# A two-layer graph network on one core: a branch hint at the head of every engine loop

**Trace summary.** The page is one execution under the profiler, slowest core; times in us unless marked ns, Lnnn a source line. Parts: engine busy times, 40 slices in busy tenths (PEclk is TensorE's granted clock), DMA queues, the critical chain, the costliest instruction groups (busy, mean ns, idle before and its releaser), DMA issues. The chain is left out here.

```text
span 3651.7 us, 73093 instructions
## 1 busy us (share of the span) xinstructions
PE 2818.9 (77%) x20270; PEld 1869.5 (51%) x20270; DVE 1436.9 (39%) x4326; ACT 1246.6 (34%) x6520; POOL 1667.5 (46%) x1749
## 2 busy tenths in 40 slices
PE   8877777777777877777698878888878888788884
PEld 6644455454454555545475545544545455445442
DVE  4433333333333433334353443443444334434444
ACT  4332333323333333233242333333333333333332
POOL 3354544444444554445333444444554444444441
PEclk9977867777787777777756787777887777777876
DMA  5322222222222222222251222222222222222225
GB/s 161 93 70 59 70 64 68 64 64 63 66 68 65 76 69 68 65 62 71 74 177 56 64 61 62 61 61 61 65 63 62 61 62 61 61 61 61 63 62 155
DMA packets 226728, 264.39 MB, mean 72 GB/s; under 512 B 69464, under 2 KB 186944, under 8 KB 226566
## 3 DMA queue, kind: packets, MB, share of 16 engines
q0 software_dynamic: 85280, 156.13, 15.7%
q1 hardware_dynamic: 134854, 103.78, 9.9%
q10 hardware_dynamic: 6560, 4.10, 0.4%
HBM read 215.71 MB, written 48.09 MB: 72 GB/s over the span
## 5 line engine op out<-in xcount | busy, mean ns | idle before, releaser
L946 POOL DMA_INDIRECT G<-table,idx x1662 | 1594.4, 959 | 1720.9 <-DVE idx L1200 1218.8
L821 PE MATMUL aps<-Pr,S 128*32 128x160 f32 (+1 forms) x13296 | 1084.7, 405 | 272.8 <-issue 267.8
L821 PEld LDWEIGHTS aps<-Pr,S 128*32 128x32 f32 x13296 | 550.1, 128 | 690.5 <-issue 605.8
L1092 ACT ACTIVATE agg_sb<-aps 128x64 f32<-128x64 f32 x554 | 123.7, 223 | 1758.0 <-remote 1043.4
L810 DVE TENSOR_TENSOR Pr<-wps,G 128x384 f32<-128x384 f32 x554 | 307.2, 555 | 987.9 <-PE wps L799 412.5
L1188 DVE TENSOR_TENSOR S<-eq,meta_sb 128x384 f32<-128x384 f32 x554 | 307.9, 556 | 879.2 <-remote 727.1
L808 DVE TENSOR_TENSOR Pr<-wps,G 128x288 f32<-128x288 f32 x1385 | 549.9, 446 | 0.0
L1007 PE MATMUL tps<-ident,agg_sb 128*96 128x128 f32 (+1 forms) x554 | 197.7, 357 | 407.1 <-issue 272.7
L801 PE MATMUL wps<-tp_sb,query 64*128 64x224 f32 x1662 | 468.5, 424 | 2.8 <-issue 2.8
L799 PE MATMUL wps<-fc_sb,hid 100*128 100x192 f32 x1662 | 433.8, 410 | 10.4 <-issue 10.4
L1007 PEld LDWEIGHTS tps<-ident,agg_sb 128*96 128x96 f32 (+1 forms) x554 | 79.7, 144 | 624.6 <-issue 567.4
(11 more groups left out here) (121 smaller groups left out, 1719.2 us busy)
## 6 DMA issues: line engine op xcount, KB each, us to landing
query<-query_t SPq DMA_DIRECT2D x139, 192.0 KB
G<-table,idx POOLq DMA_INDIRECT x1662
rad<-split_d SPq DMA_DIRECT2D x417, 54.0 KB
acc<-zero POOLq DMA_DIRECT2D x40, 400.0 KB, 3.6
acc<-sums SPq DMA_DIRECT2D x554, 20.0 KB
table<-rows SPq DMA_DIRECT2D x20, 400.0 KB, 2.8
accin<-acc SPq DMA_DIRECT2D x20, 400.0 KB, 4.0
accout<-acc SPq DMA_DIRECT2D x20, 400.0 KB, 5.6
```

The source lines that it names most:

```text
L821: return nc.tensor.matmul(out_ap, s_ap, p_ap[:, cols], start=start, stop=stop, tile_position=tile)
L946: pool.indirect_dma_start(out=G[:, j, c, :], out_offset=None, in_=table[n][:, :], in_offset=bass.IndirectOffsetOnAxis(ap=idx[:, j, c:c + 1 ...
```

**Old kernel.**

| | before |
|---|---|
| median of three runs | 2458.65 us |
| span of the profiled execution | 3651.7 us |
| PE matmul busy | 2818.9 us (77%) |
| DVE, ACT, POOL busy | 1436.9, 1246.6, 1667.5 us |
| mean granted TensorE clock, profiled | 0.775 |

**Reference program.**

```python
h = jnp.maximum(_layernorm(x, axis=-1), 0.0)
x = x + _L0_gnn_ref(h, node_vec1, src, dst, edge_attr_4, edge_attr_12, ...)
h = jnp.maximum(_layernorm(x, axis=-1), 0.0)
x = x + _L1_gnn_ref(h, src, dst, edge_attr_64, edge_attr_4, ...)
# inside a layer, for every edge:
#   w = silu(edge_features @ W_fc1) @ W_fc2   (layer 0)   or   edge_query @ tp_weight   (layer 1)
#   message = w * projected[src] * edge_attr_4 ;  segment_sum(message, dst) ;  two linear maps
```

**Modification.** Every loop of this kind is opened with a flag that arms a branch hint: the first instructions of each pass, on each engine, name the place of the branch that closes the loop. The bodies, the trip counts and the semaphores stay. The loops of the other path (`Else`, which isn't taken with this input) and the loop of the zero stores keep their form.

```diff
 def rolled(eng, count, body, tail=1):
     body(0)
-    with eng.Fori(1, count - tail) as i:
+    with eng.bass.Fori(1, count - tail, engines=[eng.engine], hint_back_edge=True) as i:
         body(i)
     for i in range(count - tail, count):
         body(i)
...
-                        with sp.Fori(2, NQUAD - 3) as i:
+                        with sp.bass.Fori(2, NQUAD - 3, engines=[sp.engine], hint_back_edge=True) as i:
                             quad(i)
```

**Forecast.** The prediction took the edge phases, with PE busiest, to bound the kernel. It expected next to no gain and a hint price of 134 x 0.18 = 24 us, a quarter counted, 6 us: 2465 us, 8 times in 10 between 2435 and 2488.

**Outcome.** Change in run time: +0.27%.

The changed kernel takes 2461.5 us (median; 2460.55 to 2465.99) against 2456.3 us (2452.19 to 2459.64) of the kernel before, measured beside it: a ratio of 1.0027, interval [1.0017, 1.0037]. That is 5.2 us more by the medians, and 4.2 to 9.1 us by the interval.

A forecast was written before the change was run, and what follows sets the result against it.

The forecast's parts named there:

- an edge costs next to nothing now: Loop edges of the edge phases: PE goes on without a gap, DVE after 0.18 us; next to nothing to gain.
- at most 0.18 us for a hint: Head of each edge-phase pass: the whole DVE edge fits in 0.18 us, taken as a hint's most; 134 passes, 24 us.
- a quarter of 24 us falls on the path in the passes, 6 us: Edge-phase passes: idle time and PE's issued matmuls cover most of the hints' 24 us; a quarter, 6 us, counts.
- the slower rival: PE's sequencer itself limits the unprofiled run: all 24 us show, more at loop exits, about 2485 us; slower by over 0.3%: 0.38.
- PE is the busiest engine, and the others follow it: The two edge phases: the time lies there, PE busiest, the other engines following it through semaphores.
- ACT's 4.22 us in layer 1 are a late semaphore of PE: ACT's loop edge, layer 1: 4.22 us before its first instruction come from PE's late semaphore, which also explains DVE's 4.01 us.

**Why the prediction came true, and for which reasons it did not.**

The prediction was 2465 us with no gain expected; measured were 2461.5 us, 5.2 us more than before (4.2 to 9.1 us by the interval). The size is right. The place is not: the prediction put the price into the passes, where hardly any of it is.

**Main cause: two late jumps of SP at the ends of the edge phases.** Each edge phase ends with a jump of SP (SyncE) over the path that isn't taken, to a barrier at which the other engines already stand. In the changed kernel SP needs 2.61 us and 2.43 us from that jump to its next instruction, where the kernel before needs 0.13 us each time. The difference, 4.8 us, is nearly all of the 5.2 us measured, and at least half of what the interval allows. The passes hardly paid: POOL's gathers set their pace, and the gaps between the gathers add up to 506.2 us with the change and 505.7 us before. With each hint executed once ahead of its loop instead of in each pass, the jumps took 0.45 and 0.43 us and the kernel a ratio of 1.0005 [0.9996, 1.0014] instead of 1.0027. The two traces differ by more than the medians, 10.3 us; the largest other part, 3.5 us, is longer gathers, whose lengths also vary between kernels without hints on POOL; whether the change has a part in that stays open.

By their order in time, what SP waits for is a transfer of instructions: in the changed kernel a queue of the kind `instruction` (q14) has a record of 8192 bytes at 2419.8 us, between the jump (2418.9) and the next instruction (2421.35), while before, queues of this kind have a record of 16384 bytes at 2406.6 us and the next one at 2428.7 us, none around the jump at 2411.0. All five long jumps of SP in the traces have a record of 8192 bytes ahead of SP's next instruction, and no short one has. That SP waits for it is my reading of this order; no row names what releases SP.

**Step "an edge costs next to nothing now": right.** The closing branch takes 208 ns on PE, 56 on DVE and 45 on ACT and POOL (medians), the longest 230 ns, and in mid-phase the queues of instructions are empty, from 395 to 1169 us in layer 0 and from 1388 to 2378 us in layer 1. From a closing branch's start to the next sequencer instruction it is 158 to 320 ns (medians), at most 354 where the branch goes back. Hence no gain of microseconds was to be had; with the hint the way from DVE's closing branch to the next instruction in layer 0 is 196 ns instead of 320, and the hint takes 73 ns there itself. Even a loop body four times as long didn't change that: 2457.6 us without and 2458.3 us with the hint.

**Step "at most 0.18 us for a hint": right as a bound, though not as it was read.** The 0.18 us were DVE's idle time at an edge; from its closing branch to the next sequencer instruction alone it is 0.19 to 0.32 us (medians before), while the page of the changed kernel has DVE idle for only 2.5 us ahead of all 554 comparisons. One hint holds the stream for 58 to 89 ns where many stand in a row, 89 on PE.

**Step "a quarter of 24 us falls on the path in the passes, 6 us": the size came out by chance.** One hint per pass on PE alone measured 1.0008 [0.9993, 1.0022], which can't be told from none, and with hints on every engine the gaps between the gathers of all 134 passes grew by 0.5 us together. PE had matmuls to work off, as I had assumed: at each of its 140 hints in the changed kernel a matmul was still at work, in the median for another 290 ns. Of the 5.2 us, 4.8 are accounted for by the jumps. I had named loop exits only as an addition to the slower rival. They were the item, though at a jump some 46 us behind the loop's last edge and not at the edge itself.

**Step "PE is the busiest engine, and the others follow it": PE is the busiest, but it doesn't set the pace.** In the trace I argued from POOL waited 1218.8 us for DVE's indices, so that it looked like a follower. In the next trace of the same kernel POOL starts a gather every 1.25 us with hardly another wait, 831 of them in each layer's 1040 us, and PE is idle for 17% of the time in layer 0 and 5% in layer 1. A hint of 0.09 us a pass is too small to show: with the hint on PE alone layer 1 took 1038.4 us against 1038.0. With sixteen hints on PE in each pass layer 0 took 1038.1 us against 1040.6 before, and layer 1 1087.3 against 1038.0: layer 0 swallowed 1.4 us a pass in place of a wait for DVE, and layer 1, where PE has 0.8 us of idle time, did not. Sixteen on ACT and POOL gave a ratio of 1.0009, on DVE 1.0013.

**Step "ACT's 4.22 us in layer 1 are a late semaphore of PE": right.** In the changed kernel's trace the same instruction waits 0.96 us, and there it is named: for PE's sums. ACT's closing branch takes at most 63 ns in the kernel before, and ACT's next sequencer instruction starts 242 ns after it in layer 1 (median; at most 290 in all), so no wait of microseconds is in it.

**What stays open.** Why the two jumps are late. Three sizes occur, each kernel having one recorded execution: 0.13, 0.43 to 0.45, and 2.4 to 2.7 us. SP executes the same 7820 instructions where PE alone has the hint, and yet its jump goes from 0.13 to 0.43 us; so its length doesn't depend on SP's own stream alone. The sizes go with the records of 8192 bytes on the queues of instructions: none within 1.6 us of the jump at 0.13 us, one 1.0 to 1.3 us after it at 0.43 to 0.45 us, when SP has gone on, and one 0.9 to 1.0 us after it at 2.4 to 2.7 us, while SP waits. What makes the difference between the three, no row shows. The long size occurs only where SP executes hints in its passes (five of eight such jumps), never in the eighteen jumps of the others, but with hints on SP alone both jumps take 0.13 us. ACT's jump took 2.39 us once where ACT and POOL had sixteen hints and SP none, so it isn't peculiar to SP. So each late jump is on an engine with hints in its passes, but that the executed hint makes it late is argued, not shown: sixteen hints on DVE, and on ACT and POOL, left SP's jumps at 0.43 us, but one hint on ACT, DVE and POOL together without SP was not tried, nor the same hints with the barrier's code moved. Nor do the rows show what hid about half of the 1.4 us of sixteen hints on PE in layer 1.

**What to carry to other kernels.**

Before you add a branch hint, look in the trace at the way from each closing branch to the next instruction and at the queues of instructions in mid-loop. Here the one was at most 354 ns and the other were empty, so that little was there to gain and the forecast was mostly the price. Look for that price at the jumps that follow the loop on the engine that arrives last at the next barrier, and not only in the passes: here two such jumps of SP took 2.61 and 2.43 us instead of 0.13, and 60 to 89 ns a hint on each engine left the gaps between the gathers as they were (506.2 us against 505.7). And when a suspected cost is multiplied to make it visible, divide the result stage by stage: sixteen hints cost 69 us in one layer and 1 us in the other, which says how much each layer can swallow and not what one hint costs.

**What the runs showed that I had not expected.**

- SP's jump out of the `If` took three lengths, 0.13, about 0.44 and 2.4 to 2.7 us, and an edit to PE's loops alone took it from the first to the second.
- Something is given back even where nothing waits for microseconds: on DVE in layer 0 the way from the closing branch to the next instruction went from 320 to 196 ns, on ACT in layer 1 from 242 to 159. The hint's own 60 to 73 ns take most of that.
- The late jump isn't the loop's own edge: SP's at 2418.9 us comes 46 us after the loop's last closing branch (2372.8 us).
- The waits in the trace that the prediction was read from pointed to the wrong pace-setter, while its median lengths of closing branches (PE 208 ns, ACT 45 ns, DVE 56 ns) are those of the second trace.
- No version tried beats the kernel before.
